# Expert layers one step behind the fronts instead of two, and 42 products over constant bits in the first step

**Profile.** One profiled execution on the slowest core, in us unless ns is written; L12 is line 12 of the kernel. 1 busy time (PEld: TensorE's weight loads), 2 busy tenths in 40 slices (PEclk: granted clock), 3 DMA queues, 4 the chain that ended last, 5 costly groups with the idle time before them and its releaser, 6 DMA issues.

```text
span 253.5 us, 5895 instructions
## 1 busy us (share of the span) xinstructions
PE 207.6 (82%) x2356; PEld 88.8 (35%) x2356; DVE 161.9 (64%) x331; ACT 104.2 (41%) x188; POOL 79.3 (31%) x122
## 2 busy tenths in 40 slices
PE   0677875799799899976257799999899979999882
PEld 0354541234334434336056342525134323222220
DVE  4332852235967777993678688787969684754261
ACT  1238432133543453421253545465373645534430
POOL 4000563333453363005654180624414050101010
PEclk9999999579979999997856799999999999999998
DMA  7550499999999598230012857492909375576611
GB/s 158 126 151 20 127 221 219 243 239 244 233 257 228 142 286 255 76 83 3 6 35 78 219 145 182 124 222 80 222 24 233 79 191 114 133 178 178 144 31 41
DMA packets 26282, 37.85 MB, mean 149 GB/s; under 512 B 15888, under 2 KB 17104, under 8 KB 26256
## 3 DMA queue, kind: packets, MB, share of 16 engines
q1 hardware_dynamic: 19376, 19.92, 32.7%
q0 software_dynamic: 5216, 16.98, 26.3%
q10 hardware_dynamic: 1664, 0.58, 1.1%
HBM read 17.79 MB, written 2.83 MB: 81 GB/s over the span
## 4 chain that ended last, share of the span: by engine, by line
PE 53%; DVE 20%; ACT 8%; DMA 7%; issue 6%; POOL 5%; SPq 0%; DVEq 0%; ACTq 0%
PE PS L671 10%; PE PS L647 9%; PE PS L810 7%; PE PS L781 6%; DMA G<-Gs 5%; PE PS L797 5%; ACT H L485 4%; POOL st L391 4%; DVE lead L1066 3%; DVE Htab L928 2%; PE PS L683 2%; PE PS L723 2%; PE PS L821 2%; DVE nrm L1035 2%; DVE st L1029 2%
## 5 line engine op out<-in xcount | busy, mean ns | idle before, releaser
L228 POOL DMA_DIRECT2D G<-Gs x64 | 33.4, 529 | 61.0 <-ACT Gs L469 55.5
L647 PE MATMUL PS<-A,BD 32*32 32x256 f32 x1024 | 35.7, 404 | 9.4 <-ACT Gs L469 7.3
L1045 DVE SCALAR_TENSOR_TENSOR H2g<-PS,nb_s,WB 128x1024 f32<-128x1024 f32 x24 | 30.8, 1282 | 12.2 <-PE PS L797 12.1
L485 ACT ACTIVATE H<-PS,b_s 128x512 f32<-128x512 f32 x48 | 30.3, 681 | 17.4 <-PE PS L781 17.3
L972 DVE COPY Gs<-PS 128x512 f32<-128x512 f32 x32 | 20.9, 686 | 20.9 <-PE PS L647 11.5
L671 PE MATMUL PS<-G,cnt 128*64 128x512 f32 x128 | 32.7, 645 | 0.0
L469 ACT ACTIVATE Gs<-PS 128x512 f32<-128x512 f32 x32 | 17.6, 595 | 32.9 <-PE PS L647 28.9
L797 PE MATMUL PS<-H,W2s 64*64 64x512 f32 x192 | 26.1, 614 | 4.2 <-ACT H L485 4.2
L781 PE MATMUL PS<-X,W1s 64*128 64x512 f32 x96 | 28.0, 662 | 0.7 <-ACT H L485 0.7
L810 PE MATMUL PS<-H2g,W3s 128*64 128x512 f32 x96 | 25.4, 615 | 0.4 <-DVE H2g L1045 0.4
L647 PEld LDWEIGHTS PS<-A,BD 32*32 32x32 f32 x1024 | 16.2, 106 | 25.7 <-issue 11.1
(11 more groups left out here) (112 smaller groups left out, 300.2 us busy)
## 6 DMA issues: line engine op xcount, KB each, us to landing
G<-Gs POOLq DMA_DIRECT2D x64, 256.0 KB, 6.7
WB<-gate_scratch SPq DMA_DIRECT2D x48, 256.0 KB, 5.0
xb<-ids_scratch SPq DMA_DIRECT2D x8, 256.0 KB, 3.6
h_out<-Y SPq DMA_DIRECT2D x8, 256.0 KB, 3.9
GG<-gate_scratch SPq DMA_DIRECT2D x64, 12.0 KB
vo_scratch<-VOs SPq DMA_DIRECT2D x2, 256.0 KB, 2.1
VOr<-vo_scratch SPq DMA_DIRECT2D x4, 128.0 KB, 3.0
wk_s<-wk SPq DMA_DIRECT2D x2, 128.0 KB, 4.5
```

Source lines behind the costliest of these rows:

```text
L228: eng.dma_start(G2[half % G2_RING][first::8, :, :], Gs[n % GS_RING][:, m, :]).then_inc(sent[n % GS_RING][m], 16)
L485: ins = act.activation(H1[q][:, u * HT:(u + 1) * HT], PS[:, B_L1 + u, :], ACT.Relu, bias=b1_s[:, u, q:q + 1])
L647: ins = pe.matmul(PS[32 * x:32 * x + 32, B_G + i, w * NV:(w + 1) * NV], BD[n % BD_RING][rows, x].rearrange("p c f -> p (c f)")[:, w::2], A ...
L1045: dve.scalar_tensor_tensor(out=H2g[q][:], in0=two_banks(l2_bank(q)), scalar=nb2_s[:, q:q + 1], in1=WB[s % RING][:, q, :], op0=ALU.max, op1 ...
```

**Old kernel.**

| what | us |
|---|---|
| median of the 3 runs (253.98 to 254.03) | 254.02 |
| the profiled execution: its own time | 255.31 |
| the profiled execution: span from the first to the last instruction | 253.5 |
| PE busy in it | 207.6 (82%) |
| DVE busy | 161.9 (64%) |
| ACT busy | 104.2 (41%) |
| POOL busy | 79.3 (31%) |
| mean granted clock of PE | 0.936 |

**Reference program.**

```python
h = weight.T[x]                                   # (64, 128, 64)
h = h + attention(layernorm(h))                   # 8 heads, sigmoid scores within each sequence
n = layernorm(h)
gates = softmax over the best 2 of 6 experts of router(n)   # router: 64 -> 32 -> 6, relu between
out = sum over experts: gate * (relu(relu(n W1 + b1) W2 + b2) W3 + b3)
h = h + out
```

**Modification.**

`LAG` becomes 1: there are nine steps, and step i carries the layers of tile i - 1. The orders inside a step are rewritten to go with that:

- PE: `router(i)` stands first; `turn_gates(i)` stands after `layer3(s, 0)`, where it stood after `layer3(s, 2)`.
- DVE: `rank_experts(i)` stands first, then `gate2(s, 0)`, `two_best(i)`, `result(s - 1)` (one step later than before), `gates(i)`, `gate2(s, 1)`, `normalise(i + 1)`, `gate2(s, 2)`; `variance` is done at the end of the step before.
- ACT: the exponentials stand ahead of `relu1(s, 1)` and `relu1(s, 2)`; `take_h` between them; `gates_out(i)` and `gates_hi(s)` after `relu1(s, 2)`; `squares(i + 2)` and the router's relu (`hidden_out(i + 1)`) at the end of the step.
- The router's logits go to a free part of bank `B_X + 1`, the turned gates to `B_H`; waits are changed to fit.
- SP's code is the same, but what it does in a step follows `LAG`: the store of tile i - 1's result stands at the end of its step i, ahead of the next `x_load` and the next store of gates.
- PE gets 42 products of the constants' bits read as bf16 (128x128 by 128x512, their result is never read): 10 before `gather(0)`, 4 before `gather(1)`, 16 before `turn_rows(0)`, 5 before `hidden(0)`, 3 before the loop, 4 in step 0.

```diff
-LAG = 2
+LAG = 1
...
+            def keep_warm(n):
+
+                any_bits = cst[:].bitcast(BF16)
+                for _ in range(n):
+                    pe.matmul(PS[:, B_L1, :], any_bits[:, 0:P], any_bits[:, P:P + 512], start=True, stop=True)
...
+            pe.wait_ge(gs_dve, 2 * UNITS)
+            keep_warm(10)
             gather(0)
+            keep_warm(4)
             gather(1)
+            keep_warm(16)
             turn_rows(0)
+            keep_warm(5)
             hidden(0)
+            keep_warm(3)
             for i in range(STEPS + LAG):
                 a, b, s, ahead = i < STEPS, i >= LAG, i - LAG, i + 1 < STEPS
+                if a:
+                    router(i)
                 if b:
                     layer1(s, 1)
                     layer2(s, 0)
-                if a:
-                    router(i)
                 if i + 2 < STEPS:
                     gather(i + 2)
                 if b:
                     layer1(s, 2)
                     layer2(s, 1)
                     layer3(s, 0)
+                    if a:
+                        turn_gates(i)
                     layer2(s, 2)
+                if i == 0:
+                    keep_warm(4)
                 if 0 <= s + 1 < STEPS:
                     layer1(s + 1, 0)
                 if b:
                     layer3(s, 1)
                 if ahead:
                     turn_rows(i + 1)
+                if a and not b:
+                    turn_gates(i)
                 if b:
                     layer3(s, 2)
-                if a:
-                    turn_gates(i)
                 if ahead:
                     hidden(i + 1)
                 if b:
                     turn_out(s)
...
+            variance(1)
             for i in range(STEPS + LAG):
-                if ahead:
-                    variance(i + 1)
-                if b:
-                    gate2(s, 0)
-                    if ahead:
-                        normalise(i + 1)
                 if a:
                     rank_experts(i)
                 if b:
-                    gate2(s, 1)
+                    gate2(s, 0)
                 if a:
                     two_best(i)
-                if b:
-                    gate2(s, 2)
-                else:
+                if s >= 1:
+                    result(s - 1)
+                if not b:
                     normalise(i + 1)
                 if a:
                     gates(i)
+                if b:
+                    gate2(s, 1)
+                    if ahead:
+                        normalise(i + 1)
+                    gate2(s, 2)
                 if i + 2 < STEPS:
                     centre(i + 2)
                 if i + 3 < STEPS:
                     one_hot_ids(i + 3)
-                if b:
-                    result(s)
+                if i + 2 < STEPS:
+                    variance(i + 2)
+            result(STEPS - 1)
...
             for i in range(STEPS + LAG):
-                if ahead:
-                    squares(i + 1)
-                if a:
-                    act.wait_ge(rh_ps, i + 1)
-                    ...
-                if b:
-                    relu1(s, 1)
-                    gates_hi(s)
                 if a:
                     act.wait_ge(rt_dve, RT * i + 4)
                     act.activation(ex[:], ex[:], ACT.Exp).then_inc(ex_act, 1)
                 if b:
-                    relu1(s, 2)
+                    relu1(s, 1)
+                if i + 2 < STEPS:
+                    take_h(i + 2)
                 if a:
                     act.wait_ge(rt_dve, RT * i + 11)
                     act.activation(rt[:, 5, :], rt[:, 4, :], ACT.Exp).then_inc(ex_act, 1)
+                if b:
+                    relu1(s, 2)
+                if a and b:
+                    gates_out(i)
+                if b:
+                    gates_hi(s)
                 if 0 <= s + 1 < STEPS:
                     relu1(s + 1, 0)
-                if i + 2 < STEPS:
-                    take_h(i + 2)
                 if ahead:
                     rows_out(i + 1)
+                if a and not b:
+                    gates_out(i)
+                if i + 2 < STEPS:
+                    squares(i + 2)
                 if b:
                     act.wait_ge(l3_ps, s + 1)
                     act.activation(OT[:], PS[:, B_Y, :], ACT.Copy).then_inc(ot_sb, 1)
-                if a:
-                    act.wait_ge(gt_ps, i + 1)
-                    ...
+                if ahead:
+                    hidden_out(i + 1)
```

More of the change, by code:

```diff
@@ L211, in build @@
         B_H, B_X, B_L1, B_L2, B_Y = 0, 1, 3, 5, 7
+        C_RL = TOK // 4
         def x_load(eng, i):
@@ L391, in normalise, with gates_lo @@
                 pool.tensor_tensor(st[:, 3, :], st[:, 2, :], mhalf[:], ALU.pow).then_inc(ln_pool, 1)
+            def gates_lo(s):
+                pool.wait_ge(gp_hi, s + 1)
+                pool.wait_ge(ln_pool, 2 * min(s + LAG + 2, STEPS))
+                if s + LAG + 1 >= STEPS:
+                    pool.wait_ge(gp_ready, s)
+                pool.tensor_tensor(GP[32:D], GG[s % RING][32:D], GP[32:D].bitcast(F32), ALU.subtract)\
+                    .then_inc(gp_ready, 1)
             pool.wait_ge(gg_zero, RING)
@@ L402, in _ @@
                 if s >= 0:
[L404 to L410, removed]
+                    gates_lo(s)
                 if i + 3 < STEPS:
@@ L511, in rows_out, with hidden_out, gates_out @@
                 act.activation(X2[i % RING][:], PS[:, B_X, :], ACT.Copy).then_inc(x_sb, 1)
+            def hidden_out(i):
+                act.wait_ge(rh_ps, i + 1)
+                if i >= 1:
+                    act.wait_ge(rl_ps, i)
+                act.activation(RH[:], PS[:, B_X + 1, 0:TOK // 4], ACT.Relu, bias=rb1_s[:, 0:1]).then_inc(rh_sb, 1)
+            def gates_out(i):
+                act.wait_ge(gt_ps, i + 1)
+                if i >= 2:
+                    act.wait_ge(gate_st[i % 2], 16 * (i // 2))
+                act.activation(GT[i % 2][:], PS[0:TB * E, B_H, 0:P], ACT.Copy).then_inc(gt_sb, 1)
             act.wait_ge(ld_b, 48)
@@ L518, in _ @@
             rows_out(0)
+            squares(1)
+            hidden_out(0)
             for i in range(STEPS + LAG):
                 a, b, s, ahead = i < STEPS, i >= LAG, i - LAG, i + 1 < STEPS
-                if ahead:
-                    squares(i + 1)
-                if a:
-                    act.wait_ge(rh_ps, i + 1)
-                    if i >= 1:
-                        act.wait_ge(rl_ps, i)
-                    act.activation(RH[:], PS[:, B_X + 1, 0:TOK // 4], ACT.Relu, bias=rb1_s[:, 0:1]).then_inc(rh_sb, 1)
-                if b:
-                    relu1(s, 1)
-                    gates_hi(s)
                 if a:
@@ L717, in gather @@
                     pe.wait_ge(h_sb, i)
+                if i >= 3:
+                    pe.wait_ge(gt_sb, i - 2)
                 high = upper(Htab[:])[:, :, i * TB:(i + 1) * TB].rearrange("p k b f -> p k (b f)")
@@ L743, in hidden @@
                     pe.wait_ge(rh_sb, i)
+                    pe.wait_ge(rt_dve, RT * (i - 1) + 1)
                 for j in range(4):
```

21 lines of the change are left out of this document (5 added, 16 removed).

**Forecast.** Thin start, PE-filled middle, thin end: 150.9 + 4 x 13.85 + 0.7 + 13.4 + 12.7 + 14.8 + 0.3 = 248.2 against span 253.5, 5.3 less; 254.02 - 5.3 = 248.7 us, range 245.0 to 252.5.

**Effect.** Change in run time: -2.8%.

The changed kernel takes 248.94 us in the median of 4 runs (245.94 to 250.67), the kernel before beside it 254.03 (253.98 to 254.41). Executions come in a faster and a slower state, and the ratio, 0.9719 with a 95% interval of 0.9648 to 0.979, compares the faster ones alone (248.01 and 245.94 of the changed kernel); the medians of all give 0.980. The profiled execution took 249.88, with a span of 248.1.

What follows compares the result with a forecast made beforehand.

Steps and rivals of the forecast that it cites:

- store to pair of `WB`, tile 0: Step 1: tile 0's first `WB` pair lands 7.4 us after the gates' store is issued, at 140.6.
- step 2's router after `gather(0)`: Step 2, with the layers of tile 1, starts at 150.9; before, those layers started at 159.0, 8.1 us of lead.
- a middle step: Steps 2 to 5: 13.63 us of PE work, with 0.23 lost to `turn_out`, so 13.85 each.
- gates late, tiles 1 to 3: Landing taken as 9.6 us after the store; most lateness covered by slack, so 0.7 in all (0 to 3).
- step 6, step 7: Steps with fewer fronts: lower bounds 12.35 and 11.2 us, upper bound 13.85, taken as 13.4 and 12.7.
- step 8 and the tail: The old last stage, 14.8 us with the store, plus 0.3 for `WB` of tile 7.
- the products saved 1.2 on `gather(0)`: Start: ten products ahead raise the clock, so `gather(0)` takes 1.50 instead of 2.72 us, 1.2 less.
- The way through memory: Gates' store to `WB` landing: 9.6 us for tiles 1 to 3, 6.8 after; called most uncertain.
- The rival that this loop sets the step: Gates late every step: loop of 5.25 + landing; gain gone from landing 9.45 on, total 256 to 261 us; chance 0.06.
- The 0.69: Middle step: PE's 0.69 us wait for `relu1` ahead of `layer2(s, 2)` goes, the exponential no longer being late.
- the rank first on VectorE: Middle step: the rank takes 1.9 us, `gate2(s, 0)` starts 2.7 in, ends at 4.0; `layer2(s, 1)` covered by 1.1.
- `GG` is needed later than it lands: Middle steps: loads of q = 1, 2 and `GG` are needed later by more than they land later.

Runs made afterwards that it cites:

- a_again: The changed kernel run once more with no edit: 247.51 us (245.34 to 248.57, 6 runs), ratio 0.9791 to the kernel before.
- a_wb0: The changed kernel with tile 0's `WB` loaded ahead of the steps from the third layer's weights: ratio 0.9805 to the kernel before, second half 125.5 us.
- a_nowarm: The changed kernel without its 42 products: ratio 0.977 to the kernel before, second half 127.4 us.
- a_late4: The changed kernel with four 256 KB transfers into DRAM ahead of each store of gates: ratio 1.2234 to the kernel before, second half 190.8 us.
- a_late1: The changed kernel with one unread load of ids ahead of each store of gates: ratio 0.9785 to the kernel before, second half 129.4 us.
- a_g2first: The changed kernel with `gate2(s, 0)` put back ahead of the rank on VectorE: ratio 1.0796 to the kernel before, second half 155.2 us.
- a_g2relu: The changed kernel with `gate2(s, 0)` back ahead of the rank and `relu1(s, 1)` back ahead of the exponential: ratio 1.0352 to the kernel before, second half 140.8 us.
- a_lag2: The changed kernel with `LAG` 2 again, all else kept: ratio 0.9978 to the kernel before, second half 134.6 us.
- the last two: The changed kernel with products added in the table half, plus step 0 gates first (253.54 us) or step 0 products (245.33 us).

**Why the prediction was right, step by step.**

The forecast of 248.7 met 248.94. The mechanism was right: the start and the end set the gain, the middle stays full. The layers of tile 1, which the prediction had 8.1 us earlier, start 35.1 after `gather(0)` instead of 159.0 - 115.1 = 43.9, so 8.8 earlier, and 1.4 of that goes back by the last result. The sum, term by term:

| term | predicted | measured |
|---|---|---|
| start of `gather(0)` | 115.1 | 117.05 |
| `gather(0)` | 1.5 | 118.61 - 117.05 = 1.56 |
| a product | 0.25 | 15 of them in 3.40: 0.23 |
| store of tile 0's gates after `gather(0)` | 18.1 | 135.18 - 117.05 = 18.1 |
| store to pair of `WB`, tile 0 | 7.4 | 6.9 |
| step 2's router after `gather(0)` | 35.8 | 152.17 - 117.05 = 35.1 |
| a middle step | 13.85 | 13.80 |
| gates late, tiles 1 to 3 | 0.7 | 0 |
| step 6, step 7 | 13.4, 12.7 | 13.15, 12.5 |
| step 8 and the tail | 15.1 | 248.1 - 233.01 = 15.1 |

**What agreed by cancelling.** From `gather(0)` to the end of the span the sum was 248.2 - 115.1 = 133.1 and the trace has 131.05. The 2.0 us too many are 0.7 up to step 2, of which 0.5 is the landing of tile 0, 0.2 for four middle steps, 0.7 for late gates, 0.45 for steps 6 and 7. The table half, which I took over unchanged, was 1.95 longer in this execution. Two errors of one size hid each other; the profiled execution of a_again, with `gather(0)` at 112.71, took 245.34. So the nearness of 248.7 to 248.94 is in part luck. The prediction's 0.2% for what can be told from no change was too small as well: executions of the changed kernel lie between 245.94 and 250.67.

**The start.** As predicted the products ran at clock 1.0, and `gate2(0, 0)` became the wait (a_wb0: 1.5 to 1.7 us). That the products saved 1.2 on `gather(0)` holds for the executions where it would have been at 0.5; in a_nowarm it was at 1.0 without them.

**The way through memory** was the mis-sized term. The 9.6 us taken from the earlier trace rows for a store with a load of ids ahead was not the rule: with the head start of 1.95 it was 8.4 for tile 2 and 7.9 for tile 3, for tile 1 (2.35 ahead) 7.0; without such a load it was 7.6 for tile 4, where the prediction took 6.8. None of these was late: their `gate2(s, 0)` starts 8.7 after the store. Of the 2.8 between the two rows of before only 1.3 lay in the store (147.4 - 144.17 = 3.2 until the loads were issued, against 189.0 - 187.06 = 1.9), the rest in slower loads behind it. The rival that this loop sets the step is a real mechanism, at the length that the prediction gave it (5.25 + landing; 5.6 in a_late4), but one transfer ahead does not bring it about (a_late1). Its price was wrong in the prediction: 2.8 for each transfer ahead of the store, where a_late4 shows 1.3 to 1.7, and it takes more than one of them; with four the time goes up by 22%.

**The middle step.** The 0.69 went and `turn_out` waits 0.2, as predicted. What was not seen is how much hangs on the order: "the rank first on VectorE" was one clause of the prediction, and a_g2first and a_g2relu show that with the rank behind `gate2(s, 0)` lag 1 takes 6 us more than the kernel before, and with the relu left in its new place 21 more. My statement that a better order wins a few tenths per step held: 0.4 per full step at lag 2 (a_lag2), though that run's second half as a whole gained nothing. At lag 1 the order is the condition for the rest. The other parts of the change (the order on TensorE, `result` one step later, the new banks) were not undone one by one, so which of them are needed is open.

**The end.** That `GG` is needed later than it lands failed in the last step, where `gates_hi(7)` waited for it (ACT's, then TensorE's timeline of the changed kernel):

```profile
240.37 0.63 ACT L504 ACTIVATE GP<-GG 64x512 fp32r<-64x512 f32 x1 [2.41 <-DMA GG<-gate_scratch]
```

```profile
241.19 1.08 PE L826 MATMUL PS<-H2g,W3s 128*64 128x512 f32 x4 [0.40 <-DVE H2g L1071]
242.39 0.50 PE L830 MATMUL PS<-GP,BB 64*128 64x512 f32 x1
```

`layer3(7, 2)` ends at 241.19 + 1.01 = 242.2, so it cost 0.2.

**What to carry to other kernels.**

Taking a step of lag out of a pipeline saves the thin step at its start (8.4 us here, of which the work that it held comes back beside the layers: 4.3 to 7.4 were left), but what was ready a step early must now be made within the step: look on each engine for the short work at the head of that chain (here the rank, 1.9 us) and see whether a long instruction that waits for another engine stands in front of it. Price such a chain as a loop, from one use to the next, and compare it with the step. And compare two kernels by the stretch that the change touches, not only by their whole times, when the untouched stretch varies by as much as the change is worth; and look at the granted clock within that stretch before a difference is put down to the edit.

**What the hardware showed that I had not expected.**

**The table half, same code in eleven profiles, ended between 112.16 and 117.06** (start of `gather(0)`, all kernels of the table but the last two). Part of it comes from the start: the unit that follows the bias products began between 23.26 and 25.57. Part is the clock: where it fell to 0.5 around 70, the second and third contractions started 19.7 to 20.0 us apart, where it did not, 18.6 to 19.4. It fell there in six of the eleven and around 90 in eight, with nothing changed in that code. The Trainium skill (TensorE: Matmul & The Clock Gate, "What's actually happening") says of the products at a kernel's start that the number of them at the low clock differs from run to run. In these eleven profiles the low clock differs in the middle of a run too. And it fell in the second half of some: in a_lag2 it cost 3.1 us in step 2, in a_late1 1.2 in step 1 (16.58 instead of 15.36), while the two profiles of the changed kernel stay at 1.00 there.

**A wait in a full step can cost twice.** In a_g2first the clock fell behind every second wait of 2.28, and the step with it was 1.65 longer than the one without.
